# Five layer norms whose reciprocal is spread by a step-0 stationary operand, and an exp table asked for earlier

## The chip, the cores and the metric

One core of a Trainium2 chip runs the whole program in one launch. The metric is device time in microseconds (us). The kernel before takes 428.79 us (median of 3 runs, 427.92 to 429.21).

## What is computed

The input is x of shape (2, 16, 16, 64): two images of 256 tokens with 64 channels. Six layers follow one another, and every one but the first starts from the result of the one before it:

```python
x = neighbourhood_attention(x)            # 7x7 windows, 8 heads, gate, then a layer norm
x = group_norm_attention(x)               # group norm, full attention of 256 tokens
t = tokens(x)
t = t + dilated_attention(layernorm(t))   # 3 dilations, 3 taps each
t = t + top2_of_8_experts(layernorm(t))
t = t + causal_attention_over_batch(layernorm(t))
t = t + lstm_like_scan(layernorm(t))      # 256 steps, each needs the h and c of the step before

def layernorm(v, eps=1e-5):
    m, s = mean(v, axis=-1), var(v, axis=-1)
    return (v - m) / sqrt(s + eps)
```

So there are five layer norms, over 64 channels for each of 2 x 256 tokens. The group norm of the second layer is rsqrt(var + 1e-3) over 8 groups, and its attention is a softmax over 256 keys.

## The kernel before, in words

Activations lie channel-major: tile [128, 256] holds batch 0's 64 channels in partitions 0 to 63 and batch 1's in 64 to 127, with the 256 tokens along the free axis. A projection is one matmul with a block-diagonal weight. Each engine (TensorE, VectorE, ScalarE, GpSimd) has its own program, written out by hand in the order in which it runs, and the engines meet by named semaphores (`pe.wait_ge(on("rs"), n)`); no scheduler moves anything.

A layer norm is spread over three engines, under the name `norm` on TensorE (lines 477 to 498) and on VectorE (768 to 785), and `root` on ScalarE (306 to 315). For norm n:

- TensorE multiplies by a centring matrix (L479, writes v - mean into `dif_bank`), then runs blank matmuls.
- ScalarE squares the centred values into `sq` (L311). VectorE meanwhile copies them out of PSUM into `dif` (L772).
- TensorE takes `sq` as stationary operand, half by half, against the column `means` (L488): this gives the variance token-major, [128 tokens, 2 halves x 2 batches]. Blank matmuls follow.
- ScalarE takes the square root into `sd` (L314), VectorE the reciprocal `rs` (L774, [128, 4]).
- VectorE copies `rs` 64 times along the free axis into `rsw` (L775, [128, 256]), and TensorE transposes the two halves of `rsw` (L496). `rs_bank` then holds each token's reciprocal in all 64 partitions of its batch.
- VectorE multiplies `dif` by `rs_bank` (L785, or L783 in two parts in norm 3).

A blank matmul (`keep_clock`, L394) multiplies a tile of zeros, 128 x 512 in bf16, into a bank that nobody reads; the kernel has them wherever TensorE would wait. `norm` has three kinds of place: 3 of them after L479 (2 and a bias part of the scan, `b_part`, in norm 5), 3 before the wait for `rs`, 2 behind the spread.

ScalarE loads a function table when it comes to a function that the loaded one lacks, and `ask_table` (L252 to 255) runs a one-column activation of a wanted function ahead of time, so that the load happens there. In the second layer ScalarE takes the root of the group variance (L320), copies k and v out of PSUM (L323, L325), and then runs the four exponentials of the softmax (L329), the first of which loads its table. VectorE gives each of the four its row minimum (L813), and reciprocals and scalings of the results (L817, L820). TensorE turns the four results (L529).

Of the kernel before, what the change touches and what calls it, by code (L numbers as in the profile page):

```python
# [17 lines left out]
ACT = mybir.ActivationFunctionType  # L18
AX = mybir.AxisListType

P = 128
B, SIDE, C = 2, 16, 64
N = SIDE * SIDE
HALVES = N // P
# [39 lines left out]
def cols(tile, columns, name):  # L64

    at = 0
    for n, w in columns.items():
        if n == name:
            return tile[:, at:at + w]
        at += w  # L70
    raise KeyError(name)

def build(nc, x, const, later, vec, positions, w0, w1, w2, w3, w4, w5, out):
    with ExitStack() as ctx:
        def sb(name, shape, dt=F32):
            return ctx.enter_context(nc.sbuf_tensor(name, shape, dt))
# [3 lines left out]
        def on(name):  # L81

            if name not in semaphores:
                semaphores[name] = ctx.enter_context(nc.semaphore("s_" + name))
            return semaphores[name]
# [11 lines left out]
        def c(name):  # L97
            for tile, columns in ((cst, CONST), (ltr, LATER)):
                if name in columns:
                    return cols(tile, columns, name)  # L100
# [23 lines left out]

        sq, dif = sb("sq", [P, N]), sb("dif", [P, N])
        sd, rs = sb("sd", [P, HALVES, B]), sb("rs", [P, HALVES, B])
        rsw = sb("rsw", [P, HALVES, B, C])
        epsc = sb("epsc", [P, 2])
        blank = sb("blank", [P, 512], BF16)
        lno = sb("lno", [P, N])  # L130
# [58 lines left out]
        ident = c("ident")  # L189

        dif_bank, var_bank, rs_bank = ({n: bank[3 * (n == 5) + i] for n in range(1, 6)} for i in (0, 1, 2))
# [57 lines left out]
        def _(act):  # L249
# [68 lines left out]

            act.wait_ge(on("gvar"), 1)
            act.activation(gtm[:, 2:3], gtm[:, 1:2], ACT.Sqrt, scale=-1.0, bias=epsc[:, 1:2]).then_inc(on("gsd"), 1)  # L320

            act.wait_ge(on("k1_mm"), 1)
            act.activation(k1[:], bank[1][:, 0:N], ACT.Identity, bias=v("bk1")).then_inc(on("k1"), 1)  # L323
# [63 lines left out]
        def _(pe):  # L387
            mm = pe.matmul

            def keep_clock(free_bank, n):  # L390

                for _ in range(n):
                    mm(free_bank[:], blank[:, 0:P], blank[:], start=True, stop=True, skip_group_check=True)  # L394
# [70 lines left out]
            for g in range(2):  # L465
                pe.wait_ge(on(f"of{g}"), 1)
                for b in range(B):
                    m = mm(bank[1][b * C:(b + 1) * C, 0:N], cols(w0s, W0, f"proj{g}"), of[:, g, b * N:(b + 1) * N],
                           start=(g == 0), stop=(g == 1), skip_group_check=True)
# [3 lines left out]
            def b_part(parity, k):  # L473
                return mm(bank[3 * parity + k][:, 0:CHUNK], w5s[:, (6 + k) * P:(7 + k) * P], ones[:],  # L474
                          start=True, stop=False, skip_group_check=True)

            def norm(n, src):

                mm(dif_bank[n][:, 0:N], c("centre"), src, start=True, stop=True).then_inc(on("dif_mm"), 1)  # L479
                keep_clock(rs_bank[n], 2)  # L480
                if n < 5:
                    keep_clock(rs_bank[n], 1)
                else:

                    b_part(0, 0)
                pe.wait_ge(on("squares"), n)
                for h in range(HALVES):
                    m = mm(var_bank[n][:, h * B:(h + 1) * B], sq[:, h * P:(h + 1) * P], c("means"), start=True, stop=True)  # L488
                m.then_inc(on("var_mm"), 1)
                if n == 5:  # L490
                    b_part(0, 1)
                    b_part(0, 2)
                keep_clock(rs_bank[n], 3)
                pe.wait_ge(on("rs"), n)
                for h in range(HALVES):
                    m = pe.transpose(rs_bank[n][:, h * P:(h + 1) * P], rsw[:, h].rearrange("p b c -> p (b c)"), ident)  # L496
                m.then_inc(on("rs_mm"), 1)
                keep_clock(var_bank[n], 2)

            pe.wait_ge(on("y0"), 1)  # L500
            norm(1, y0[:])

            keep_clock(bank[1], 4)
# [8 lines left out]
            for h in range(HALVES):  # L512
                m = mm(bank[6][:, h * P:(h + 1) * P], xn[:, h * P:(h + 1) * P], cols(w1s, W1, "v"),
                       start=True, stop=True)
# [3 lines left out]
            for u in range(4):  # L518
                b, qt = u // 2, u % 2
# [4 lines left out]
            for u in range(4):  # L524
                b, qt = u // 2, u % 2
                pe.wait_ge(on("pn1"), u + 1)
                for ch in range(HALVES):

                    m = pe.transpose((bank[7] if b == 0 else bank[0])[:, ch * N + qt * P:ch * N + (qt + 1) * P],  # L529
                                     pn1[:, u, ch * P:(ch + 1) * P], ident)  # L530
# [3 lines left out]
            for b in range(B):  # L534
                pe.wait_ge(on(f"pt1_{b}"), 1)
                for ch in range(HALVES):
                    m = mm(bank[1][b * C:(b + 1) * C, 0:N], v1[:, ch, b * C:(b + 1) * C], pt1[:, b, ch],
                           start=(ch == 0), stop=(ch == 1))
# [4 lines left out]
            keep_clock(bank[6], 2)  # L543
            pe.wait_ge(on("t1"), 1)
            norm(2, t1[:])

# [7 lines left out]
            for n in range(9):  # L555
                pe.wait_ge(on("qk"), n + 1)
                for h in range(HALVES):
                    m = mm(bank[1][:, (n * HALVES + h) * B:(n * HALVES + h + 1) * B], qk[:, n // 3, n % 3, h * P:(h + 1) * P],  # L558
                           c("eighths"), start=True, stop=True)
# [5 lines left out]
            for n in range(9):  # L565
# [4 lines left out]
                for h in range(HALVES):  # L570
                    m = pe.transpose(bank[2 + n % 4][:, h * P:(h + 1) * P], wb[:, d, j, h], ident)
                m.then_inc(on("w_turned"), 1)

            for d in range(3):
# [3 lines left out]
                m = mm(bank[6][:, 0:N], cols(w2s, W2, "proj"), wv[:, d, 2], start=False, stop=(d == 2))  # L578
            m.then_inc(on("proj2_mm"), 1)
            keep_clock(bank[2], 2)  # L580
            pe.wait_ge(on("t2"), 1)
            norm(3, t2[:])

            pe.wait_ge(on("x3"), B)
            pe.wait_ge(on("w3_in"), 16)
            for h in range(HALVES):
                for b in range(B):
                    u = h * B + b
                    m = mm(bank[2][:, u * E:(u + 1) * E], x3[:, b, h * P:(h + 1) * P], cols(w3s, W3, "gate"),  # L590
                           start=True, stop=True)
# [26 lines left out]
            for h in range(HALVES):  # L618
                for b in range(B):
                    u, at = h * B + b, b * N + h * P  # L620
                    pe.transpose(cwb[0:3 * E, at:at + P], cwp[:, u].rearrange("p a e -> p (a e)"), idb[:])
                    m = pe.transpose(bank[4][0:E, at:at + P], cw[:, u], ident)
# [13 lines left out]
            for b in range(B):  # L636
                mm(bank[7][b * C:(b + 1) * C, 0:N], cols(w3s, W3, "b2")[0:E], cwf[:, b * N:(b + 1) * N],
                   start=False, stop=False, skip_group_check=True)
# [57 lines left out]
        def _(dve):  # L696
# [3 lines left out]
            def link(ins):  # L700

                links[0] += 1
                ins.then_inc(on("dve_link"), 1)
                dve.wait_ge(on("dve_link"), links[0])
# [63 lines left out]
            def norm(n, dst, done):  # L768

                dve.wait_ge(on("squares"), n)
                dve.tensor_copy(dif[:], dif_bank[n][:, 0:N]).then_inc(on("dif"), 1)  # L772
                dve.wait_ge(on("root"), n)
                link(dve.reciprocal(rs[:], sd[:]))  # L774
                dve.tensor_copy(rsw[:], rs[:][:, :, :, None].broadcast_to([P, HALVES, B, C])).then_inc(on("rs"), 1)  # L775
                dve.wait_ge(on("rs_mm"), n)
                dve.wait_ge(on("dif"), n)
                if n == 3:

                    dve.wait_ge(on("x3_zero"), 1)  # L780
                    for b in range(B):
                        r = slice(b * C, (b + 1) * C)
                        tt(dst[r, b], dif[r, :], rs_bank[n][r, 0:N], ALU.mult).then_inc(on(done), 1)  # L783
                else:
                    tt(dst, dif[:], rs_bank[n][:, 0:N], ALU.mult).then_inc(on(done), 1)  # L785

            norm(1, lno[:], "lno")
            dve.wait_ge(on("lno"), 1)
            ts(t0[:], lno[:], v("lng"), v("lnb"), ALU.mult, ALU.add).then_inc(on("t0"), 1)
# [24 lines left out]
            for u in range(5):  # L814
# [11 lines left out]
            stt(out=t1[:], in0=bank[2][:, 0:N], scalar=v("bp1"), in1=xn[:], op0=ALU.add, op1=ALU.add)\  # L826
                .then_inc(on("t1"), 1)
            norm(2, x2[:], "x2")

# [36 lines left out]
            for n in range(9):  # L867
# [4 lines left out]
            stt(out=t2[:], in0=bank[6][:, 0:N], scalar=v("bp2"), in1=t1[:], op0=ALU.add, op1=ALU.add)\  # L872
                .then_inc(on("t2"), 1)
            norm(3, x3[:], "x3")

# [11 lines left out]
            for u in range(4):  # L888
                dve.wait_ge(on("top"), u + 1)
                m = dve.max_index(topi[:, u], top[:, u], pg3[:, u])  # L890
# [6 lines left out]
            for k, dst in ((0, ca), (1, cb)):  # L897
                dve.wait_ge(on("picked"), k + 1)
                m = tt(dst[:], dst[:], top[:, :, k:k + 1].broadcast_to([P, 4, E]), ALU.mult)
# [179 lines left out]
```

## Time and profile before

| What | Value |
|---|---|
| median of 3 runs | 428.79 us (427.92 to 429.21) |
| the profiled execution's own time | 428.27 us |
| its span, from first to last instruction | 426.5 us |
| what lies around the span | 1.8 us |
| busy: TensorE matmul, VectorE, ScalarE | 68%, 61%, 50% of the span |
| mean granted TensorE clock, share of 2.4 GHz | 0.632 |

Busy shares here are means over stages that have little in common: the 256 scan steps fill the span from about 118 us on, and all that this change touches lies ahead of that. So the places are read one by one: in the timeline (each row: start in us, length in us, engine, line, operation, result<-inputs, shapes, count, and in brackets how long the engine had been idle and which instruction's end released it), in the chain of waits (start, length, what), and in the rows by line.

### The profile page before, as it was taken

The numbers are of one execution on the slowest core, as the hardware profiler recorded it, in microseconds if no ns is written. First come the engines' busy times: TensorE is split into PE (matmuls) and PEld (weight loads), VectorE is DVE, ScalarE is ACT, GpSimd is POOL, SyncE is SP. The second block draws the span as 40 slices with busy tenths as digits, with TensorE's granted clock in tenths as the row PEclk, the third lists the DMA queues.
The fourth block names the chain that finished last, engine by engine and source line by source line (L and its number), as shares of the span: only waits on it lengthen the run. The fifth ranks groups of instructions, "written<-read, shape, count | busy, mean of one in ns | idle before, by whom it ended". The sixth has DMA issues, their size and how long they took to land.

```text
span 426.5 us, 11844 instructions
## 1 busy us (share of the span) xinstructions
PE 292.1 (68%) x3273; PEld 224.0 (53%) x3278; DVE 258.1 (61%) x2308; ACT 212.3 (50%) x1172; POOL 12.2 (3%) x22
## 2 busy tenths in 40 slices
PE   6899889989866666665566666655666666556663
PEld 3466348642555555555555555555555555555552
DVE  1785454655456666666666666666666666666665
ACT  2787262253645555555555555555555555555552
POOL 5320000000000000000000000000000000000000
PEclk9999998899965555555555555555555555555555
DMA  7500000000000000000000000000000000000000
GB/s 277 222 3 2 0 2 1 0 2 0 1 2 2 0 0 0 0 0 0 0 0 0 0 0 0 0 0 0 0 0 0 0 0 0 0 0 0 0 0 12
DMA packets 2972, 5.60 MB, mean 13 GB/s; under 512 B 1424, under 2 KB 1680, under 8 KB 2960
## 3 DMA queue, kind: packets, MB, share of 16 engines
q1 hardware_dynamic: 2672, 5.09, 3.2%
q10 hardware_dynamic: 288, 0.36, 0.2%
q8 instruction: 6, 0.10, 0.1%
q14 instruction: 6, 0.05, 0.0%
HBM read 5.32 MB, written 0.13 MB: 13 GB/s over the span
## 4 chain that ended last, share of the span: by engine, by line
ACT 39%; PE 38%; DVE 14%; issue 8%; DMA 1%; SPq 0%; ACTq 0%; DVEq 0%
PE bank L665 18%; ACT bank L383 17%; ACT go L377 10%; ACT gi L371 8%; DVE ha L949 6%; DVE terms_a L949 4%; PE bank L424 2%; PE bank L446 2%; PE bank L394 2%; PE bank L435 1%; PE bank L597 1%; PE bank L558 1%; PE bank L609 1%; DMA cst<-in_const 1%; PE bank L479 1%
## 5 line engine op out<-in xcount | busy, mean ns | idle before, releaser
L665 PE MATMUL bank<-ha,vparts 128*128 128x1 f16 x1536 | 95.5, 169 | 117.5 <-DVE ha L949 117.5
L665 PEld LDWEIGHTS bank<-ha,vparts 128*128 128x128 f16 x1536 | 74.7, 106 | 140.3 <-DVE ha L949 140.3
L371 ACT ACTIVATE gi<-bank 128x1 f32<-128x1 f32 x256 | 43.8, 171 | 151.7 <-PE bank L665 151.7
L383 ACT ACTIVATE bank<-bank,hc,gi 128x2 f32<-128x2 f32 x256 | 83.4, 326 | 0.0
L946 DVE TENSOR_SCALAR go<-go 128x1 f32<-128x1 f32 x256 | 39.3, 154 | 72.2 <-ACT go L377 72.2
L665 PE MATMUL bank<-hb,vparts 128*128 128x1 f16 x768 | 69.5, 165 | 0.0
L949 DVE CUSTOM_DVE_ANT_0 terms_a<-bank,go 128x3 f32<-128x3 f32 x256 | 41.1, 161 | 29.5 <-ACT bank L383 0.2
L661 PE MATMUL bank<-x,w5s 128*128 (+1 forms) x198 | 56.0, 358 | 0.1
L474 PE MATMUL bank<-ones,w5s 128*128 128x8 f32 x198 | 55.7, 356 | 0.0
L955 DVE SCALAR_TENSOR_TENSOR cell<-bank,gi,hc 128x1 f32<-128x1 f32 x256 | 54.7, 214 | 0.0
L665 PEld LDWEIGHTS bank<-hb,vparts 128*128 128x128 f16 x768 | 53.9, 104 | 0.0
L377 ACT ACTIVATE go<-bank 128x3 f32<-128x3 f32 x256 | 52.2, 204 | 0.0
L661 PEld LDWEIGHTS bank<-x,w5s 128*128 128x128 f32 x198 | 49.0, 308 | 0.6 <-DVE x L785 0.6
L474 PEld LDWEIGHTS bank<-ones,w5s 128*128 128x128 f32 x198 | 48.8, 306 | 0.1
L959 DVE TENSOR_TENSOR hc<-hs,cell 128x1 f32<-128x1 f32 x256 | 40.8, 159 | 8.8
L373 ACT ACTIVATE bank<-bank 128x1 f32<-128x1 f32 x256 | 42.7, 167 | 0.0
L952 DVE CUSTOM_DVE_ANT_0 terms_b<-bank,go 128x4 f32<-128x4 f32 x256 | 40.0, 156 | 0.0
L957 DVE TENSOR_TENSOR hs<-bank,go 128x1 f32 x256 | 38.0, 149 | 0.0
L394 PE MATMUL bank<-blank 128*128 128x512 bf16 x77 | 22.4, 402 | 1.9 <-POOL blank L221 1.4
L949 DVE DVE_READ_ACCUMULATOR2_ANT ha<- 128x1 f16 x256 | 21.8, 85 | 0.0
L952 DVE DVE_READ_ACCUMULATOR2_ANT hb<- 128x1 f16 x256 | 21.8, 85 | 0.0
L287 ACT ACTIVATE pr<-sc,nmx 128x176 f32<-128x176 f32 x32 | 13.8, 433 | 4.2 <-DVE nmx L736 4.1
(215 smaller groups left out, 293.8 us busy)
## 6 DMA issues: line engine op xcount, KB each, us to landing
rel<-in_positions SPq DMA_DIRECT2D x4, 352.0 KB, 6.7
w3s<-in_w SPq DMA_DIRECT2D x1, 804.0 KB, 10.5
ltr<-in_later SPq DMA_DIRECT2D x1, 709.0 KB, 8.6
w2s<-in_w SPq DMA_DIRECT2D x1, 640.0 KB, 9.6
w5s<-in_w SPq DMA_DIRECT2D x1, 576.0 KB, 11.4
w0s<-in_w ACTq DMA_DIRECT2D x1, 336.0 KB, 4.0
w1s<-in_w SPq DMA_DIRECT2D x1, 256.0 KB, 8.8
w4s<-in_w SPq DMA_DIRECT2D x1, 192.0 KB, 11.3
```

Source lines behind the costliest of these rows:

```text
L371: act.activation(gi[:], bank[pre + 1][:, at:at + 1], ACT.Sigmoid, scale=1.0 / PRE)
L373: act.activation(gt, bank[pre][:, at:at + 1], ACT.Tanh, scale=1.0 / PRE)\
L377: act.activation(go[:, two, 0:3], bank[pre + 2][:, at:at + 1].broadcast_to([P, 3]), ACT.Sigmoid, scale=1.0 / PRE).then_inc(on("o_gate"), 1)
L383: act.activation(tc_ends, gt.broadcast_to([P, 2]), ACT.Tanh, scale=gi[:], bias=hc[:]).then_inc(on("tanh_c"), 1)
L474: return mm(bank[3 * parity + k][:, 0:CHUNK], w5s[:, (6 + k) * P:(7 + k) * P], ones[:], start=True, stop=False, skip_group_check=True)
L661: return mm(bank[3 * parity + k][:, 0:CHUNK], w5s[:, k * P:(k + 1) * P], x5[:, bass.ds(start, CHUNK)], start=False, stop=False, skip_group ...
L665: return mm(bank[3 * parity + k][:, at:at + 1], vparts[:, part, k], h, start=False, stop=False, skip_group_check=True)
L946: ts(go[:, two, 3:4], o, -1.0, None, ALU.mult).then_inc(on("minus_o"), 1)
L949: dve.tensor_tensor_reduce(terms_a[:, two], tq[:, 0:3], go[:, two, 0:3], HSCALE, 0.0, ALU.mult, ALU.add, ha[:]).then_inc(on("ha_ready"), 1)
L952: dve.tensor_tensor_reduce(terms_b[:, two], tq, go[:, two], -HSCALE, 0.0, ALU.mult, ALU.add, hb[:]).then_inc(on("hb_ready"), 1)
L955: stt(out=cell[:], in0=gt, scalar=gi[:], in1=hc[:], op0=ALU.mult, op1=ALU.add)\
L959: tt(hc[:], hs[:, bass.ds(t, 1)], cell[:], ALU.mult).then_inc(on("hc_ready"), 1)
```

## The change

Three edits. In each layer norm the copy into `rsw` is gone: VectorE's reciprocal itself raises `rs`, and in place of two transposes TensorE runs four real fp32 matmuls, one for each half of the tokens and each batch. Their stationary operand is one column of `rs` read 64 times over (a step of 0), [128, 64], their moving operand the identity, and each writes 64 partitions of `rs_bank` x 128 columns. In norms 1 to 4 one blank matmul fewer stands after the centring, and in all five one fewer before the wait for `rs`. And ScalarE asks for the exp table right behind the group norm's root, ahead of the copies of k and v.

```diff
-        rsw = sb("rsw", [P, HALVES, B, C])
...
             act.activation(gtm[:, 2:3], gtm[:, 1:2], ACT.Sqrt, scale=-1.0, bias=epsc[:, 1:2]).then_inc(on("gsd"), 1)
+            ask_table(ACT.Exp)
...
                 mm(dif_bank[n][:, 0:N], c("centre"), src, start=True, stop=True).then_inc(on("dif_mm"), 1)
                 keep_clock(rs_bank[n], 2)
-                if n < 5:
-                    keep_clock(rs_bank[n], 1)
-                else:
-
+                if n == 5:
                     b_part(0, 0)
...
-                keep_clock(rs_bank[n], 3)
+                keep_clock(rs_bank[n], 2)
                 pe.wait_ge(on("rs"), n)
                 for h in range(HALVES):
-                    m = pe.transpose(rs_bank[n][:, h * P:(h + 1) * P], rsw[:, h].rearrange("p b c -> p (b c)"), ident)
+                    for b in range(B):
+                        m = mm(rs_bank[n][b * C:(b + 1) * C, h * P:(h + 1) * P], rs[:, h, b:b + 1].broadcast_to([P, C]),
+                               ident, start=True, stop=True)
                 m.then_inc(on("rs_mm"), 1)
...
                 dve.wait_ge(on("root"), n)
-                link(dve.reciprocal(rs[:], sd[:]))
-                dve.tensor_copy(rsw[:], rs[:][:, :, :, None].broadcast_to([P, HALVES, B, C])).then_inc(on("rs"), 1)
+                dve.reciprocal(rs[:], sd[:]).then_inc(on("rs"), 1)
                 dve.wait_ge(on("rs_mm"), n)
```

On TensorE, norm 2 before (L488 is the variance, L394 the blanks, L496 the transposes of `rsw`, L551 the next layer's first projection):

```order
L479 MATMUL bank<-t,cst 128x256 [waits s_t1]
L394 MATMUL bank<-blank 128x512 x3
L488 MATMUL bank<-cst,sq 128x2 [waits s_squares]
L488 MATMUL bank<-cst,sq 128x2
L394 MATMUL bank<-blank 128x512 x3
L496 MATMUL bank<-cst,rsw 128x128 [waits s_rs]
L496 MATMUL bank<-cst,rsw 128x128
L394 MATMUL bank<-blank 128x512 x2
L551 MATMUL bank<-x,w2s 128x256 [waits s_w2_in,s_x2]
```

and the same place in the changed kernel, from the blanks after the centring on (L485 is the variance, L494 the spread, L550 the projection):

```order
L394 MATMUL bank<-blank 128x512 x2
L485 MATMUL bank<-cst,sq 128x2 [waits s_squares]
L485 MATMUL bank<-cst,sq 128x2
L394 MATMUL bank<-blank 128x512 x2
L494 MATMUL bank<-cst,rs 64x128 [waits s_rs]
L494 MATMUL bank<-cst,rs 64x128 x3
L394 MATMUL bank<-blank 128x512 x2
L550 MATMUL bank<-x,w2s 128x256 [waits s_w2_in,s_x2]
```

Two blanks are gone, one on either side of the variance, and two transposes have become four matmuls of half the width; all stand in the same order.

On ScalarE between the group norm's root and the second layer norm, before (L320 is the root, L323 and L325 copy k and v, L329 the exponentials):

```order
L320 ACTIVATE gtm<-gtm,epsc 128x1 [waits s_gvar]
L323 ACTIVATE k<-bank,vcs 128x256 [waits s_k1_mm]
L325 ACTIVATE v<-bank 128x256 [waits s_v1_mm]
L329 ACT_TABLE_LOAD
L329 ACTIVATE p,sm<-bank,nm 128x256 [waits s_neg_max1] x4
L332 ACTIVATE pt<-bank 128x512 [waits s_p1_turned]
```

and in the changed kernel (L319 is the root, L254 the table request):

```order
L319 ACTIVATE gtm<-gtm,epsc 128x1 [waits s_gvar]
L254 ACT_TABLE_LOAD
L254 ACTIVATE junk<-epsc 128x1
L323 ACTIVATE k<-bank,vcs 128x256 [waits s_k1_mm]
L325 ACTIVATE v<-bank 128x256 [waits s_v1_mm]
L329 ACTIVATE p,sm<-bank,nm 128x256 [waits s_neg_max1] x4
L332 ACTIVATE pt<-bank 128x512 [waits s_p1_turned]
```

The load stands ahead of the copies, with one small activation more, and no second load follows.

## Rows read from the trace of the kernel before

**Rows 1.** Chain of waits (start us, us, what): a scan step's tanh, first and last.

```profile
118.77 0.33 ACT bank L383
...
421.60 0.28 ACT bank L383
```

**Rows 2.** Timeline of norm 2, all engines.

```profile
63.33 0.38 ACT L311 ACTIVATE sq<-bank 128x256 f32<-128x256 f32 x1 [2.20 <-PE bank L479]
...
63.77 0.52 PEld L488 LDWEIGHTS bank<-cst,sq 128*128 128x128 f32 x4 [0.32 <-ACT sq L311]
...
64.23 0.81 PE L394 MATMUL bank<-blank 128*128 128x512 bf16 x3
64.41 0.26 ACT L314 ACTIVATE sd<-bank,epsc 128x4 f32<-128x4 f32 x1 [0.70 <-PE bank L488]
64.71 0.18 DVE L774 RECIPROCAL rs<-sd 128x4 f32<-128x4 f32 x1 [0.54 <-ACT sd L314]
64.92 0.29 DVE L775 COPY rsw<-rs 128x256 f32<-128x256 f32 x1
65.27 0.20 PEld L496 LDWEIGHTS bank<-cst,rsw 128*128 128x128 f32 x2 [0.72 <-DVE rsw L775]
...
65.74 0.42 DVE L785 TENSOR_TENSOR x<-dif,bank 128x256 f32<-128x256 f32 x1 [0.53 <-PE bank L496]
```

**Rows 3.** Chain of waits in norm 2.

```profile
63.29 0.65 PE bank L394 x3
```

**Rows 4.** Timeline of the first layer's output projection, four matmuls of 64 columns (L468).

```profile
42.59 0.38 PE L394 MATMUL bank<-blank 128*128 128x512 bf16 x1
...
42.90 1.08 PE L468 MATMUL bank<-of,w0s 128*64 128x256 f32 x8
...
44.03 0.48 DVE L765 SCALAR_TENSOR_TENSOR pg<-bank,vcs,gate 128x256 f32<-128x256 f32 x1 [4.68 <-PE bank L468]
```

**Rows 5.** By line: count, then duration of one in ns (min/median/max), starts, shapes.

```profile
L468 PE MATMUL bank<-of,w0s x8: 379/379/430, 42.9 to 43.6; 128*64 128x256 f32 x8
...
L513 PE MATMUL bank<-w1s,xn x4: 273/275/275, 53.5 to 53.8; 128*128 128x128 f32 x4
```

**Rows 6.** Timeline of norm 5, from the last blanks to the product.

```profile
115.91 0.81 PE L394 MATMUL bank<-blank 128*128 128x512 bf16 x3
...
115.94 0.18 DVE L774 RECIPROCAL rs<-sd 128x4 f32<-128x4 f32 x1 [0.47 <-ACT sd L314]
...
116.49 0.20 PEld L496 LDWEIGHTS bank<-cst,rsw 128*128 128x128 f32 x2 [0.27 <-DVE rsw L775]
...
116.97 0.42 DVE L785 TENSOR_TENSOR x<-dif,bank 128x256 f32<-128x256 f32 x1 [0.53 <-PE bank L496]
```

**Rows 7.** Timeline of the second layer's softmax, and a later table request's activation.

```profile
53.50 0.61 PE L513 MATMUL bank<-w1s,xn 128*128 128x128 f32 x4
53.70 0.47 ACT L323 ACTIVATE k<-bank,vcs 128x256 f32<-128x256 f32 x1 [2.45 <-PE bank L511]
...
54.55 1.28 ACT L329 ACT_TABLE_LOAD   x1
54.96 1.52 DVE L813 TENSOR_REDUCE nm<-bank 128x1 f32<-128x256 f32 x4 [1.21 <-PE bank L521]
...
55.84 0.47 ACT L329 ACTIVATE p<-bank,nm 128x256 f32<-128x256 f32 x1
...
60.92 0.20 ACT L255 ACTIVATE junk<-epsc 128x1 f32<-128x1 f32 x1
```

**Rows 8.** Two stretches: busy us (count) by engine, granted clock (PEclk), DMA, GB/s.

```profile
65.15:71.97 6.82, 6.62 (x45) 5.81 (x45) 3.56 (x11) 2.64 (x5) 0.00 (x0) 1.00 0.00 1
72.00:78.80 6.80, 6.58 (x23) 5.33 (x25) 3.03 (x12) 2.87 (x6) 0.00 (x0) 0.50 0.00 0
```

**Rows 9.** Chain of waits in the third layer: fp32 matmuls of 256 columns, two stretches.

```profile
68.21 0.43 PE bank L551 x2
...
73.80 2.77 PE bank L562 x6
```

## The prediction

> **What bounds the kernel now.** I read the chain of waits first. It shows one dependency chain through TensorE, ScalarE and VectorE, and nearly three quarters of it is the scan: its first and last tanh start at 118.77 and 421.60 us, 302.8 us for 255 steps, 1.19 us each [rows 1]. The change touches nothing in a scan step, so I take those as they are; what the change can give or cost lies in the first 118 us, where the same chain runs through all five norms and through the second layer's softmax. For those I read the timeline, because it shows who released whom; then the rows by line for the duration of a single matmul; last the stretches with their granted clock. 0.3% of the time, 1.29 us, is about what a measurement of this kernel can tell from no change.
>
> **The norm, link by link** [rows 2]. In norm 2 the reciprocal runs from 64.71 to 64.89, the copy `rsw` from 64.92 to 65.21, the first weight load of the transposes starts 0.06 later at 65.27, and the product starts at 65.74. So the copy with its hand-over stands fully on the path, and from first load to product the spread takes 0.47 us.
>
> *Copy removed.* The load can follow the reciprocal by the same 0.06: 64.95 in place of 65.27, a gain of 0.32 us in each norm where TensorE is ready by then.
>
> *Two transposes become four fp32 matmuls.* No row shows this shape. The nearest is the first layer's projection L468: also four fp32 matmuls with a stationary operand of 64 columns, also writing alternately the lower and the upper 64 partitions, but with 256 moving columns. From its first pass at 42.90 to the reader at 44.03 it takes 1.13 us [rows 4]. It has eight passes (two for each matmul). One after the other they would need eight times 0.215, since two passes of 256 columns on the full array take 0.43 [rows 9], so 1.72 us; they took 1.08. So passes for the two halves of the array run side by side, in four pairs. A pass of 128 columns is shorter by 379 - 273 = 106 ns [rows 5]; four pairs of it give 1.13 - 4 x 0.106 = 0.71 us, against 0.47 now: 0.24 us more. Bounds: no dearer than eight passes one by one, 7 x 0.112 (four such passes of L513 take 0.61 with the last 0.275 long [rows 5, 7]) + 0.05 for the first load + 0.275 + 0.05 to the reader = 1.16; no cheaper than the transposes, 0.47, which stream half the columns through the array. I take 0.71, as the row nearest in form gives it; a load with step 0 appears in no row, and I price it as one of 64 columns.
>
> Norms 1 to 4 thus gain 0.32 - 0.24 = 0.08 us each, 0.32 together.
>
> *One blank fewer before the wait for `rs`.* Blanks start 0.215 apart ((0.81 - 0.38) / 2 [rows 4, 6]). In norm 2 they start at 64.23, 64.45, 64.66 [rows 2]. From the start of a blank to the first pass of L468 it is 42.90 - 42.59 = 0.31 [rows 4], where a further blank would follow after 0.215. So after three blanks the spread could start at 64.97, after two at 64.76; `rs` arrives at 64.95. The edit therefore hides the blanks, with 0.19 us to spare, and by itself is worth 0.02.
>
> *Norm 5 is different.* Three bias parts of the scan stand among its matmuls, so its blanks start late: 115.91, 116.13, 116.34, while the reciprocal ends at 116.12 [rows 6]. Before, the blanks already held the transposes (load at 116.49). With two, the spread starts at 116.13 + 0.31 = 116.44, though `rs` is there at 116.18; the product then starts at 116.44 + 0.71 = 117.15 instead of 116.97: 0.18 us lost. Here the copy was free, and the dearer spread is not.
>
> *One blank fewer after the centring, norms 1 to 4.* The chain names these blanks on the path, 63.29 to 63.94 [rows 3], but the timeline doesn't bear it out: the square ends at 63.71, and the load of L488 starts at 63.77, released by it [rows 2]. That is the hand-over of 0.06 as elsewhere, so the third blank held nothing up. Price 0; ScalarE's square covers it before and after.
>
> *The two blanks behind the spread* stay. In norm 5 the last pass of the spread starts some 0.32 before the reader, at 116.83; two blanks end their streaming at 116.83 + 0.31 + 2 x 0.215 = 117.57, and x5 is there at 117.15 + 0.42 + 0.06 = 117.63. Hidden by 0.06; elsewhere a slower product or more work follows. On VectorE only the copy and its wait leave; nothing queues up behind.
>
> **The table.** ScalarE's load of 1.28 us stands at 54.55, behind the copies of k and v, and the first exponential starts at 55.84 [rows 7]. In front of k's copy the engine idles 2.45 us, until TensorE's k arrives; the load and its small activation need 1.28 + 0.20, so they fit with about 1 us left (without that idle time they would cost up to 1.5). What is late next: the first row minimum, started at 54.96, takes a quarter of 1.52 plus its tail, 0.42, so 55.38, and the exponential starts 0.04 later, at 55.42 instead of 55.84: 0.42 gained, not 1.28. It passes on: the minima come 0.38 apart and the exponentials 0.46 or so, so they stay ahead; VectorE scales, TensorE turns and ScalarE copies behind them, all waiting for these today. Bounds 0 and 0.42.
>
> **Sum.** -0.32 + 0.18 - 0.42 = -0.56 us. With x for what a spread takes beyond 0.47 it is 4 (x - 0.32) + (x - 0.06) - 0.42 = 5x - 1.76, which I use below. Against the profiled execution's 428.27: 427.7. That execution lies 0.52 below the median of the runs; what will be measured is a median, so I forecast 428.79 - 0.56 = **428.2 us**, 0.13% less.
>
> **Rivals.**
>
> - *The spread is as cheap as the transposes* (x = 0): -1.76, 427.0. Faster by over 0.3% needs x below 0.10, a spread below 0.57 us. For it: the step-0 load reads one column only. Against: L468 shows what four pairs cost, and the streaming of the identity is untouched by the load. 0.08.
> - *Slower: the passes don't pair up.* If the step-0 loads of the two halves wait for each other, or the order of passes keeps both halves from running side by side, the spread takes 1.16, x = 0.69, the sum is +1.69, 430.5 us. It decides for slower beyond 0.3% from a spread of 1.08 us on. For it: the shape is in no row. Against: L468 alternates halves in the same order and pairs. 0.07.
> - *The clock.* TensorE is granted 2.4 GHz up to 72.0 us and 1.2 GHz from there to 78.8 [rows 8]; the third layer's logits, matmuls of only 2 moving columns, run just before the fall. There six passes took 2.77 us that take 3 x 0.43 at full clock [rows 9]: 1.5 us. Nine blanks leave the norms. If that brings a second such stretch, the time is about 1.5 more, 429.7: 0.06. If the shifted program escapes the first, 1.5 less, 426.7: 0.07. Against both: the norms keep six of eight blanks, and four real matmuls come in for two transposes.
> - *The table moves nothing*, or a second load follows: the sum is -0.14, 428.6 or 428.7: 0.02. The order of the changed kernel shows one load only.
>
> **How the numbers follow.** My forecast holds 0.70. Faster by over 0.3%: 0.08 + 0.07 = 0.15. Slower: 0.07 + 0.06 = 0.13. Within: 0.70 + 0.02 = 0.72. The range runs from 426.8, just under the cheap spread, to 429.9, over the second slow stretch; it leaves out the unpaired passes and the vanished stretch, 0.14.
>
> **What would show it.** In the profile after: the spread's first load 0.06 behind the reciprocal in norms 1 to 4, held by blanks in norm 5; 0.71 us from it to the product; the passes' starts in pairs; the variance's load still 0.06 behind the square; a table load at about 51.2 and the first exponential some 0.4 us sooner after the scores; the scan at 1.19 us a step. A spread of 0.5 or of 1.1 us, an exponential that waits for something else than its minimum, or another stretch of half clock would make the prediction wrong.

## The result and the profile after

The changed kernel takes 427.03 us (median of 20 runs, 426.23 to 427.96); the kernel before, in 20 runs beside it, 428.21 (427.73 to 429.21). The ratio is 0.9971, with a 95% interval of 0.9965 to 0.9977: 1.0 to 1.5 us faster, where 0.56 was forecast. The time lies in the range; the gain is about twice the sum. The time itself, 427.03, is 1.2 us below the forecast 428.2: about half of that is the base, since the median of before is 428.21 in 20 runs and was 428.79 in the 3 that the forecast starts from; the other half is the gain. It is also, to the hundredth, what the rival of a spread as cheap as the transposes gave (428.79 - 1.76); that is chance, as the spread's own time below shows.

The timeline of norm 2 in the changed kernel (L485 is the variance, L494 the spread) answers to [rows 2]:

```profile
64.14 0.38 ACT L310 ACTIVATE sq<-bank 128x256 f32<-128x256 f32 x1 [2.20 <-PE bank L479]
...
64.58 0.52 PEld L485 LDWEIGHTS bank<-cst,sq 128*128 128x128 f32 x4 [0.54 <-ACT sq L310]
...
65.05 0.59 PE L394 MATMUL bank<-blank 128*128 128x512 bf16 x2
65.22 0.26 ACT L313 ACTIVATE sd<-bank,epsc 128x4 f32<-128x4 f32 x1 [0.70 <-PE bank L485]
65.52 0.18 DVE L773 RECIPROCAL rs<-sd 128x4 f32<-128x4 f32 x1 [0.54 <-ACT sd L313]
65.75 0.41 PEld L494 LDWEIGHTS bank<-cst,rs 128*64 128x64 f32 x8 [0.61 <-DVE rs L773]
...
66.46 0.42 DVE L783 TENSOR_TENSOR x<-dif,bank 128x256 f32<-128x256 f32 x1 [0.76 <-PE bank L494]
```

The spread's load follows the reciprocal by 0.05 us (65.70 to 65.75), and load to product is 0.71, as priced. The square ends at 64.52 and L485's load starts 0.06 later, as before, though there is a blank less.

Norm 5, against [rows 6]:

```profile
115.00 0.59 PE L394 MATMUL bank<-blank 128*128 128x512 bf16 x2
...
115.03 0.18 DVE L773 RECIPROCAL rs<-sd 128x4 f32<-128x4 f32 x1 [0.47 <-ACT sd L313]
...
115.52 0.42 PEld L494 LDWEIGHTS bank<-cst,rs 128*64 128x64 f32 x8 [0.42 <-DVE rs L773]
...
116.23 0.42 DVE L783 TENSOR_TENSOR x<-dif,bank 128x256 f32<-128x256 f32 x1 [1.02 <-PE bank L494]
```

Here the reciprocal is done at 115.21, and the load starts only at 115.52. The row names the reciprocal, which had long been there: what held it are the blanks, the second of which started at 115.00 + 0.215, so 0.31 before (an experiment below takes them out).

The softmax, against [rows 7]:

```profile
52.50 1.28 ACT L254 ACT_TABLE_LOAD   x1
...
54.94 0.47 ACT L323 ACTIVATE k<-bank,vcs 128x256 f32<-128x256 f32 x1 [0.94 <-PE bank L510]
...
56.20 1.52 DVE L811 TENSOR_REDUCE nm<-bank 128x1 f32<-128x256 f32 x4 [1.21 <-PE bank L520]
...
56.66 0.47 ACT L329 ACTIVATE p<-bank,nm 128x256 f32<-128x256 f32 x1 [0.89 <-DVE nm L811]
```

The load fits with 0.94 us left, and the first exponential now waits for its row minimum. It starts 1.72 us after k's copy, where it was 55.84 - 53.70 = 2.14: 0.42 gained.

**Stage by stage.** I cut the span at the starts of the weight loads of the five centrings (L479) and of the layers' first weights, and at the scan's first and last tanh. Each column is one profiled execution, in us; "again" are unchanged kernels run once more in the experiments:

```
                          before  before   after   after
                                   again           again
start to norm 1            45.03   45.48   46.35   44.75
norm 1, group norm          7.51    7.52    7.41    7.41
second layer               10.06   10.06    9.64    9.64
norm 2                      3.62    3.62    3.53    3.52
third layer                18.03   16.59   16.60   17.72
norm 3                      4.07    4.08    3.98    3.97
fourth layer               18.50   18.50   18.50   18.50
norm 4                      3.62    3.63    3.53    3.53
fifth layer                 3.39    3.38    3.39    3.39
norm 5                      3.63    3.62    3.79    3.79
scan, 255 steps           302.79  303.25  303.22  303.28
```

What lies around these stages is 6.2 us in all four columns. What the change touches repeats to about 0.01 us: -0.42 in the second layer, -0.09 to -0.11 in norms 1 to 4, +0.16 in norm 5, together **-0.65 us** (the expectations below count 0.63). Three stages differ from execution to execution: the start by 0.5 us in the two columns of before and by 1.6 in those of after, the third layer by 1.4 and 1.1, the scan by 0.5 and 0.1. The scan isn't shorter after. The medians of 20 runs each differ by 1.18. So the question of the experiments: is the other half chance, does one edit give more than its rows, or do these three stages change with the kernel?

### The profile page after: what moved, and what is told of

It reads as the page before. It is cut to its first block, busy times and chain, and to the rows that moved or that the text cites. A ratio compares the mean times of both kernels' runs of the same rounds, so it can differ in the third digit from the quotient of the medians.

```text
span 426.2 us, 11881 instructions
## 1 busy us (share of the span) xinstructions
PE 292.1 (69%) x3293; PEld 222.9 (52%) x3299; DVE 256.7 (60%) x2303; ACT 212.4 (50%) x1173; POOL 12.0 (3%) x22
## 4 chain that ended last, share of the span: by engine, by line
PE 39%; ACT 38%; DVE 13%; issue 7%; DMA 1%; SPq 0%; ACTq 0%; DVEq 0%
PE bank L664 19%; ACT bank L383 17%; ACT go L377 11%; ACT gi L371 8%; DVE ha L947 6%; DVE terms_a L947 4%; PE bank L424 2%; PE bank L446 2%; PE bank L394 2%; PE bank L435 1%; PE bank L596 1%; PE bank L608 1%; PE bank L557 1%; DMA cst<-in_const 1%; PE bank L479 1%
## 5 line engine op out<-in xcount | busy, mean ns | idle before, releaser
L394 PE MATMUL bank<-blank 128*128 128x512 bf16 x67 | 20.3, 406 | 2.3 <-POOL blank L220 1.4
```

## The experiments

All times below are medians beside runs of the kernel before on the same chip, with the ratio's 95% interval.

**Before, once more.** No edit.

> The kernel before, unchanged, as a run of its own: it shows how the mean granted clock spreads over its executions. The prediction's terms add to -0.56 us and the medians differ by 1.18. Theory A: the 0.6 us beyond the sum is the clock. In the profile after, the stretch at 1.2 GHz behind the third layer's logits is 3.4 us long, before it is 6.8, and the mean clock of the runs after is 0.637 to 0.639 in most, 0.632 in few. By A the runs of this kernel are mostly at 0.632. Rival B: the clock falls by chance alike in both kernels, and the norms or the softmax give more than their rows say. By B the clocks here split as in the changed kernel, some two thirds at 0.637 or above. By both the time is that of before within 0.3 us.

428.37 us, before beside it 428.61; ratio 0.9991 (0.9981 to 1.0001). So a pair of medians of the same kernel can lie 0.24 us apart. Of its 12 runs 4 have a mean clock of 0.634 or less, 8 more. Its profile shows the 16.59 of the third layer that I had taken for a mark of the change: the short stretch happens in both kernels. A simple form of A, in which it comes only with the change, falls. B's split, some two thirds at 0.637 or above, doesn't come either: 5 of the 12.

**The table alone.**

```diff
             act.activation(gtm[:, 2:3], gtm[:, 1:2], ACT.Sqrt, scale=-1.0, bias=epsc[:, 1:2]).then_inc(on("gsd"), 1)
+            ask_table(ACT.Exp)
```

> The kernel before with only the exp table asked for behind the group norm. By the sum of the prediction: -0.42 us (0.1%). Theory A adds nothing here if the clock's part comes from the norms' edits; then the clocks stay mostly at 0.632. Rival B, with the softmax giving more than its rows: about -1.0.

427.89 us, ratio 0.9978 (0.9968 to 0.9989): 0.5 to 1.4 us less, more than the 0.42 forecast. In its profile the second layer takes 9.64 us, 0.42 less, and no other stage has changed but the three variable ones.

**The norms alone.** The changed kernel with that line taken out again.

> The changed kernel without the early table request: the spread by matmuls and the fewer blanks alone. By the sum of the prediction: -0.14 us. Theory A, with the clock moved by the norms' edits: about -0.8, and clocks mostly at 0.637 or above. Profile by both: spread 0.71 us in norms 1 to 4 from load to product, first exponential again 1.28 us behind the copy of v.

428.08 us, ratio 0.9985 (0.9974 to 0.9997): 0.1 to 1.1 less. Norms and second layer in the profile are those of after and of before (10.06). Neither part alone shows what is missing: the table comes out a little better than its rows, and the interval of the norms holds theirs, the 0.23 that the stages give.

**Norm 5 as before.**

```diff
-                keep_clock(rs_bank[n], 2)
+                keep_clock(rs_bank[n], 3 if n == 5 else 2)
                 pe.wait_ge(on("rs"), n)
                 for h in range(HALVES):
+                    if n == 5:
+                        m = pe.transpose(rs_bank[n][:, h * P:(h + 1) * P], rsw[:, h].rearrange("p b c -> p (b c)"), ident)
+                        continue
...
+                if n == 5:
+                    link(dve.reciprocal(rs[:], sd[:]))
+                    dve.tensor_copy(rsw[:], rs[:][:, :, :, None].broadcast_to([P, HALVES, B, C])).then_inc(on("rs"), 1)
```

> The changed kernel with norm 5 as before (copy, two transposes, three blanks ahead of them). By the prediction's term for norm 5, it is 0.18 us faster than the changed kernel, about 1.36 us below before by the medians; from the root of norm 5 to its product 1.33 us in the profile, against 1.50 in the changed kernel. If the term was wrong: no difference from the changed kernel.

427.04 us in 6 runs, ratio 0.9955 (0.9939 to 0.9972), 1.2 to 2.6 us less, where 1.36 was expected; the runs can't tell it from the changed kernel. Its profile can: root to product 1.33 us (1.50 after), and norm 5 takes 3.62 again. The term for norm 5 was right.

**The changed kernel, once more.** No edit.

> The changed kernel, unchanged, as a run of its own beside fresh runs of before. Cut into stages at the loads of the five centrings and of the layers' first weights, the profiles agree to 0.01 us in all stages that the change does not touch, and differ by 0.42 at the softmax, by 0.09 to 0.10 in norms 1 to 4 and by -0.17 in norm 5: 0.63 us in all. Three stages vary from run to run in both kernels: the start (45.0 to 46.8 us, later where the clock rises later), the third layer (18.03 or 16.59 us, as its stretch at 1.2 GHz is 6.8 or 3.4 us long) and the scan. Theory A2: these three vary alike in both kernels, the change itself is worth 0.63, and the 1.18 of the medians is a draw; then this pair of medians is 0.3 to 1.0 apart, and the stages of this profile repeat those of the changed kernel. Rival B2: the changed program meets the half clock less often, and the medians are again 1.1 or more apart.

427.51 us beside 428.68, ratio 0.9972 (0.9963 to 0.9982): the medians are 1.17 apart again, and 0.65 lies outside the interval (0.8 to 1.6). A2, by which the rest is chance, falls in this form. The profile, in the table above, has the touched stages of the first one, and this time a third layer of 17.72.

**Norm 5 without blanks ahead of the spread.**

```diff
-                keep_clock(rs_bank[n], 2)
+                keep_clock(rs_bank[n], 2 if n < 5 else 0)
                 pe.wait_ge(on("rs"), n)
```

> The changed kernel without the two blanks ahead of the spread in norm 5. By the prediction these blanks and the drain behind them hold the spread: without them it starts 0.06 us behind the reciprocal, and from the root to the product norm 5 takes 1.25 us (1.50 in the changed kernel, 1.33 before), 0.25 us less in all. If the spread waits for something else: 1.50 again.

427.37 us, ratio 0.9971 (0.9960 to 0.9982). The timeline of its norm 5:

```profile
115.02 0.18 DVE L773 RECIPROCAL rs<-sd 128x4 f32<-128x4 f32 x1 [0.47 <-ACT sd L313]
115.25 0.41 PEld L494 LDWEIGHTS bank<-cst,rs 128*64 128x64 f32 x8 [0.21 <-DVE rs L773]
...
115.96 0.42 DVE L783 TENSOR_TENSOR x<-dif,bank 128x256 f32<-128x256 f32 x1 [0.76 <-PE bank L494]
```

The load follows the reciprocal by 0.05; norm 5 takes 3.53 us instead of 3.79, 0.26 less where 0.25 was expected. By its stages this version beats both kernels; in the medians 0.26 us doesn't show. All of its 12 runs have a mean clock of 0.634 or less, and it is no slower than the changed kernel beside it.

**Blanks among the logits.**

```diff
                     m = mm(bank[1][:, (n * HALVES + h) * B:(n * HALVES + h + 1) * B], qk[:, n // 3, n % 3, h * P:(h + 1) * P],
                            c("eighths"), start=True, stop=True)
-            m.then_inc(on("logit_mm"), 1)
+                if n == 8:
+                    m.then_inc(on("logit_mm"), 1)
+                elif 1 <= n <= 6:
+                    keep_clock(bank[7], 1)
```

> The changed kernel with six blank matmuls more, one after each of the second to seventh product of the third layer's logits. They cost 6 x 0.215 = 1.3 us there. Theory A2: they keep the clock, the stretch at 1.2 GHz is gone from every profile, the matmuls behind it take half as long, and the third layer's stage takes about 16.0 us every time (16.59 or 18.03 without). The median is then 0.6 to 2.0 us below the changed kernel's and the times lie closer together. If the stretch at half clock costs nothing: 1.3 us more.

427.95 us, ratio 0.9982 (0.9968 to 0.9996), and the times spread wider than the changed kernel's beside it (426.61 to 428.90 against 427.13 to 428.08). In the profile the stretch at half clock is still there:

```profile
70.80:77.60 6.80, 6.80 (x25) 5.34 (x25) 2.55 (x10) 1.82 (x5) 0.00 (x0) 0.50 0.00 0
```

and the third layer takes 19.01 us. Six of the 12 runs have a mean clock of 0.642, higher than any of the other kernels' runs, and a mean time of 426.98; the other six 428.4 to 428.9. The expectation, that the stretch goes from every profile, missed. The two groups of runs suggest that the blanks keep the clock in some executions and are mere cost in others, and that where they keep it they give back more than they cost; no profile caught one of the 0.642 runs, so that isn't shown.

**The order of the four matmuls.**

```diff
-                for h in range(HALVES):
-                    for b in range(B):
+                for b in range(B):
+                    for h in range(HALVES):
                         m = mm(rs_bank[n][b * C:(b + 1) * C, h * P:(h + 1) * P], rs[:, h, b:b + 1].broadcast_to([P, C]),
```

> The changed kernel with the loop over batches outside that over halves, so that two matmuls for the lower 64 partitions come first and two for the upper 64 after them. By the prediction the four pairs come from matmuls for different halves of the array lying side by side. If they must be neighbours in program order, only the middle ones pair and the spread takes 0.8 to 1.0 us; if TensorE takes the passes out of order, 0.71 as in the changed kernel.

One run, 427.43 us; in norm 2 the spread's load starts at 65.12 and the product at 65.84: 0.72. The timeline, cut at 65.20, shows two passes under way at once from the first:

```profile
65.12 0.34 PE L494 MATMUL bank<-cst,rs 128*64 128x128 f32 x2
```

The pairs form in this order too. The Trainium skill, page "TensorE: Matmul & The Clock Gate", section "Part 3: Packing small matmuls", has matmuls start and end strictly in program order; by that, if a pair needs both halves of the array, only the middle ones would have paired here, and the spread would have taken 0.8 to 1.0 us. The measurement, 0.72, speaks for pairing in both orders; which pass belongs to which matmul no row tells, so what makes the pairs stays open.

**Columns without step 0.**

```diff
-                        m = mm(rs_bank[n][b * C:(b + 1) * C, h * P:(h + 1) * P], rs[:, h, b:b + 1].broadcast_to([P, C]),
+                        m = mm(rs_bank[n][b * C:(b + 1) * C, h * P:(h + 1) * P], c("centre")[:, b * C:(b + 1) * C],
```

> The changed kernel with the spread's stationary operand taken from 64 columns of the centring matrix in place of one reciprocal column read with step 0; the layer norms' reciprocals are left out of the result. The prediction prices a step-0 load as one of 64 columns: then the spread takes 0.71 us here as well. If step 0 makes the load cheaper or dearer, it differs.

One run, 426.82 us; its result lacks the reciprocals. In norm 2 the spread takes from 64.84 to 65.55, 0.71. A load with step 0 costs what a plain one of 64 columns costs.

**The same delay early and late.** Two copies of VectorE, once ahead of the second layer's last bias, once ahead of the fourth layer's sum.

```diff
             dve.wait_ge(on("o1_mm"), 1)
+            dve.tensor_copy(lno[:], y0[:])
+            dve.tensor_copy(pg[:], y0[:]).then_inc(on("delayed"), 1)
```

> The changed kernel with two copies of 256 columns on VectorE, into tiles nobody reads, on the path just ahead of the second norm: about 0.55 us, which puts the third layer's logits back to where they stand before. Twelve profiles' worth of stages say that the change is worth 0.63 us, and the medians 1.2 both times. Theory B2: the third layer's stage takes 16.6 or 18.0 us as its logits come early or late against the stretch at half clock, and the changed program is late less often; a delay here then costs more than itself, and the median comes near that of before: 0.2 to 0.6 us below it, 0.8 to 1.1 above the changed kernel's. Theory A2, the rest is a draw: 0.55 above the changed kernel's, 0.65 or so below before.

> The changed kernel with the same two copies behind the fourth layer's last matmul, ahead of the fourth norm, where the logits are long past. Theory B2: it costs its own 0.55 us and no more, so the median lies 0.55 above the changed kernel's and 0.3 to 0.5 below that of the kernel with the early delay. Theory A2: the same time as with the early delay.

The delay came out at 0.40 us in both (second layer 10.05 instead of 9.64, fourth 18.90 instead of 18.50). Early: 428.10 us (11 runs), ratio 0.9991 (0.9982 to 1.0001), 0 to 0.8 us below before. Late: 427.11 us (7 runs), ratio 0.9972 (0.9961 to 0.9983), 0.7 to 1.7 below. By their stages both keep 0.65 - 0.40 = 0.25 us of the gain, and with the sum alone (A2) both would have the same time; their means are 0.8 us apart (95% interval 0.3 to 1.3). So a delay ahead of the logits costs more than the same delay behind them, as B2 has it. Its sizes are less sure. The late kernel was to lose its own delay, and its median shows no loss; and the early kernel's time fits the 0.25 of its stages, so what stands out from the sum is the late kernel and the changed one. 9 of the early kernel's 11 runs have a mean clock of 0.634 or less, none of the late kernel's 7; but up to the logits the late kernel is the changed kernel, and of the changed kernel's 30 runs 10 have it, so 7 runs say little of a share.

**What the third layer does.** Chain of waits, the 36 passes of the logits and the six matmul passes behind them; first the changed kernel, its second profile, then the table alone, the early delay and before, once more:

```profile
69.79 3.91 PE bank L557 x36
73.70 2.41 PE bank L561 x6
```

```profile
68.19 4.32 PE bank L557 x36
72.51 2.77 PE bank L561 x6
```

```profile
68.72 4.12 PE bank L559 x36
72.84 2.77 PE bank L563 x6
```

```profile
69.48 4.53 PE bank L557 x36
74.02 2.77 PE bank L561 x6
```

```profile
69.54 4.21 PE bank L558 x36
73.75 2.77 PE bank L562 x6
```

and for the same five, in the same order, the stretches from 71 to 80 us with their granted clock (third column from the right):

```profile
71.00:74.00 3.00, 3.00 (x27) 2.98 (x27) 0.47 (x3) 0.28 (x2) 0.00 (x0) 0.99 0.01 3
74.00:77.00 3.00, 2.78 (x8) 1.81 (x8) 2.33 (x9) 1.83 (x5) 0.00 (x0) 0.50 0.00 0
77.00:80.00 3.00, 2.74 (x18) 1.79 (x17) 2.30 (x7) 1.04 (x2) 0.00 (x0) 0.94 0.00 0
```

```profile
71.00:74.00 3.00, 3.00 (x14) 2.73 (x15) 1.05 (x7) 0.62 (x2) 0.00 (x0) 0.59 0.00 0
74.00:77.00 3.00, 3.00 (x10) 1.80 (x10) 1.50 (x5) 2.05 (x3) 0.00 (x0) 0.50 0.00 0
77.00:80.00 3.00, 2.91 (x18) 2.55 (x18) 2.97 (x9) 0.20 (x2) 0.00 (x0) 0.78 0.00 0
```

```profile
71.00:74.00 3.00, 3.00 (x18) 2.82 (x18) 0.75 (x4) 0.29 (x2) 0.00 (x0) 0.71 0.00 0
74.00:77.00 3.00, 3.00 (x15) 2.05 (x14) 2.18 (x9) 2.04 (x4) 0.00 (x0) 0.72 0.00 0
```

```profile
71.00:74.00 3.00, 3.00 (x23) 3.00 (x22) 0.00 (x0) 0.00 (x0) 0.00 (x0) 0.76 0.00 0
74.00:77.00 3.00, 3.00 (x8) 2.01 (x8) 2.54 (x10) 1.18 (x4) 0.00 (x0) 0.50 0.00 0
77.00:80.00 3.00, 3.00 (x16) 2.45 (x15) 1.48 (x5) 1.69 (x3) 0.00 (x0) 0.60 0.00 0
```

```profile
71.00:74.00 3.00, 3.00 (x23) 3.00 (x24) 0.20 (x1) 0.05 (x1) 0.00 (x0) 0.83 0.00 0
74.00:77.00 3.00, 3.00 (x9) 1.98 (x9) 2.35 (x9) 1.42 (x5) 0.00 (x0) 0.60 0.00 0
```

A mean between 0.50 and 1.00 tells when the clock changed: 0.59 over three us is full clock for 0.18 of them, so it fell at 71.5. That gives, with the logits' start from the chain ("after" is from the logits' start to the clock's fall):

```
                     logits   clock   after   back   half clock,   third
                     start    fell            at     us            layer, us
before               69.08    72.0    2.9     78.8   6.8           18.03
early delay          69.48    72.6    3.1     79.4   6.8           17.93
changed, again       68.19    71.5    3.3     78.3   6.8           17.72
before, again        69.54    73.0    3.5     76.4   3.4           16.59
table alone          68.72    72.3    3.6     75.7   3.4           16.59
changed kernel       69.79    73.9    4.2     77.4   3.4           16.60
```

Before has its clock from [rows 8] and the logits' start from its chain:

```profile
69.08 4.73 PE bank L558 x36
```

The further the logits have run when the clock falls, the less of them is left at half speed. In the three rows with up to 3.3 us the half clock lasts 6.8 us, in the three with 3.5 or more it lasts 3.4, and the layer is 1.1 to 1.4 us shorter. The other profiled executions, read in the same way, fall on the same sides: 18.01 us at 3.0 in the one without blanks in norm 5, and 16.60 at 3.8 to 4.3 in the norms alone, norm 5 as before, batch outer, plain columns and the late delay. The change moves the logits against the fall: from the first norm's start to the logits' it is 69.08 - 45.03 = 24.05 us before and 69.79 - 46.35 = 23.44 in the changed kernel, 0.61 less.

## Why the prediction was right, and where it was not

**What bounds the kernel**: right. A scan step was 1.19 us before and after, and the gain came from ahead of it. But what lies ahead of the scan was read from one profile, and two of its stages, the start and the third layer, are not constants of this kernel.

**Copy and spread**: right. 0.32 gained and 0.24 paid were forecast for norms 1 to 4, a net of 0.08; they measured 0.09 to 0.11. The projection L468, less four pairs of 106 ns, gave 0.71, and that is what it took. That step 0 is priced as 64 columns, and that the passes start in four pairs, the experiments bear out. The reason given for the pairs, that passes for the two halves of the array run side by side, isn't shown: they pair in either program order.

**Norm 5**: right, 0.18 lost forecast, 0.16 measured, for the reason given: blanks and what lies behind them hold a spread that the earlier reciprocal can't use. Without them the loss is a gain (3.53 us, against 3.63 before).
The Trainium skill, page "TensorEngine Tiling (Array Packing)", section "Key Properties": a change of array tiling drains the engine. The trace after agrees, 0.31 us from the last blank's start to the spread where blanks follow one another at 0.215.

**Blanks**: priced at 0 after the centring, and 0 it was, although the chain had named them; the 0.02 ahead of `rs` is within what the norms measured.

**Table**: right, 0.42 of 0.42, with the row minimum as the next to be late.

**Sum**: -0.56 forecast, -0.65 in the stages.

**The clock was the step that failed.** I gave it two rivals with 0.06 and 0.07, a second stretch or an escape from the first, each as all or nothing, and in every other case counted the third layer alike before and after. In truth that stage takes 16.6 or about 18 us in both kernels, and in twelve profiles which of the two it is goes with how far the logits have run when the clock falls.

How often each comes, the runs tell only roughly. Every profiled execution with 6.8 us at half clock has a mean clock of 0.634 or less, but for the one with six blanks more (0.635); by that mark 44 of 86 runs of before had it and 10 of 30 of the changed kernel. At 1.44 us each this shift is worth (0.51 - 0.33) x 1.44 = 0.26 us, and 0.65 + 0.26 = 0.91, where the measured 1.2 has intervals of 1.0 to 1.5 and 0.8 to 1.6. But among kernels that are the same up to the logits the mark is on none of 6 runs (norm 5 as before), none of 7 (late delay) and all 12 (no blanks in norm 5), and the last are no slower; so the count is no firm measure.

The profiles give another estimate. Ahead of the first norm all these kernels are the same program, and in their 13 profiles the clock falls 26.4 to 27.8 us behind that norm's start. With the logits 24.05 us behind it, as before, they would have run less than 3.4 us at the fall in 8 of the 13, one of these between the two sides of the table; with 23.44, as in the changed kernel, in 3. So 4 or 5 of 13 executions would pass from the long third layer to the short one, at 1.1 to 1.4 us each 0.3 to 0.6 us, and with the 0.65 the sum is 1.0 to 1.2. That accounts for the measured gain, but it is an estimate from thirteen executions and not shown: no run counts the two kinds directly. What is shown is that the stages change by 0.65, that the measured gain lies above that, and that the same 0.40 us of delay costs more ahead of the logits than behind them.

## What to carry to other kernels

Cut the span into stages and compare several profiles of the same kernel before taking a stage's time as fixed: here the touched stages repeat to 0.01 us while others wander by 1.4 us or more, and a change that shifts a long stretch of narrow matmuls against the clock can gain or lose more than its own sum. Price a matmul shape that the trace lacks by the nearest one that writes the same halves of the array, corrected by the difference of one pass. And where an edit frees a producer, look at each place it is used: in four norms the copy was on the path, in the fifth blanks were.

## What was not expected of the hardware

The fall of the clock at the logits comes in every profile, but the half clock lasts 3.4 us in some executions and 6.8 in others of the same program, and the two lie close together: 17.72 us of third layer where the clock fell 3.3 us after the logits' start, 16.59 where it fell after 3.5. The first matmuls show the same kind of spread: the eight passes of L412, started at 9.6 us in both, took 1.51 us in the profile before and 1.94 in the profile after, which then ran 1.3 us late up to the first norm and still ended 0.3 us earlier. And six blanks among the logits left the half clock in the one execution that was profiled.
